# A two-layer LSTM on Trainium2: step 7 of three batches by seven block products, the next batch's input products and ELUs moved around it

## The chip, the cores and the metric

One Trainium2 chip, one core of it. The core has TensorE (PE in the rows, with its weight loads as PEld), VectorE (DVE), ScalarE (ACT), GpSimd (POOL) and SyncE (SP), each with an instruction queue of its own that is worked in order; semaphores order them against each other. The metric is the device time of one execution in microseconds (us), lower is better.

## The reference, cut to what matters

2048 rows of 10 points. Region and poi embeddings and coordinates go through a projection and a convolution over 3 points with ELU, which leaves 8 time steps (t = 0 to 7) of 32 features; the tanh of three further embeddings (27 features) is joined to each. Then two LSTM layers of 256 and three dense layers.

```python
conv = jax.nn.elu(lax.conv_general_dilated(nv, conv_w, (1,), 'VALID', ...) + conv_b)
emb = jnp.tanh(jnp.concatenate([car_tbl[car_idx], week_tbl[week_idx], time_tbl[time_idx]], -1))
x = jnp.concatenate([conv, jnp.broadcast_to(emb[:, None, :], conv.shape[:2] + (27,))], -1)
h = _lstm_layer(x, Wih0, Whh0, bih0, bhh0)
h = _lstm_layer(h, Wih1, Whh1, bih1, bhh1)
return ((h[:, -1, :] @ W1 + b1) @ W2 + b2) @ W3 + b3
```

One LSTM step is `g = x @ Wih.T + h @ Whh.T + bias`, four gates i, f, g, o of it, `c = sig(f) * c + sig(i) * tanh(g)` and `h = sig(o) * tanh(c)`.

## The kernel before, in words

The rows are worked in four batches of 512, and everything lies transposed: 128 partitions of the hidden dimension (two halves j = 0, 1) by 512 rows. A **cell** is one step of one layer: 8 gate tiles of 128x512 ("places": i, g, f, o of j = 0, then of j = 1; 6 at t = 0, which has no f). Every fp32 factor is split into two fp16 parts (hi and lo) and a product takes three matmuls (hi-hi, hi-lo, lo-hi), so a tile of layer 1 takes 12 matmuls and a cell 96 of them with 512 columns. A tile of layer 0 takes one matmul on `x_in` and 6 on h; what the embeddings add (`emb_gates`) is computed once a batch by 8 `emb_product` matmuls and added by DVE (`add_embeddings`).

PSUM holds four banks `acc` and four banks `aux`. Layer 1 at steps 1 to 5 (4 and 5 in the first batch) runs as a **fast cell** (`fast_cell`): a block scheme with seven block products instead of eight, written as 14 products of 12 matmuls with 256 columns. It needs sums and differences of the halves of h, made by DVE and ACT (`t_forms`, `put_t_hi`, `t_low`), copies of partial results by ACT (`part_copy`) and additions by DVE (`part_sums`).

The function `stages` yields the same list of stages to every engine, and each engine issues its own share in that order. Layer 0 runs one step or more ahead of layer 1: `lower` is a cell of layer 0 mixed with the tail of the fast cell before, `upper` is a fast cell mixed with the end of that lower cell, `rest` ends a lower cell, and `cell` is a plain one. Around the change from batch n to n+1 PE works: lower cell t = 7; the convolution of chunk 0 (t = 0 to 3) of the next batch and three `emb_product`; layer 1's plain cell t = 6; three `emb_product`; the next batch's t = 0 (`opening`, 6 matmuls); layer 1's plain cell t = 7 (`ending`) with two `emb_product` in it; the next batch's t = 1 (`opened`); the head; layer 1's t = 0; the transposes and the convolution of chunk 1 (t = 4 to 7); then lower and fast cells in turn.

The ELU of a chunk is made by three ACT functions (`elu_parts`) and then on DVE: a scaling, a reciprocal, a multiplication, an addition, and the two parts `conv_hi` and `conv_lo`. Chunk 0's is one block; chunk 1's is cut into nine pieces (`elu_piece`; 0 the scaling, 1 to 4 the reciprocal in quarters, 5 and 6, 7 `conv_hi`, 8 `conv_lo`) between DVE's other work in the first lower cell (t = 2) and the first fast cell. SP then issues 12 DMAs (`put_chunk`, L561) that move the two parts into `x_in`, once `conv_lo` is written:

```python
                sp.wait_ge(conv_hi_put, chunk_of(n, c) + 1)
                sp.wait_ge(conv_lo_put, chunk_of(n, c) + 1)
                for k in range(TT):
                    t = c * TT + k
                    put_x(sp, t, ..., x_put[0 if t == 0 else c + 1])
```

The lower cell t = 4 has `x_part = 2`: its first matmul waits until all 12 DMAs of chunk 1 have landed (`x_count(2, n)` is `(n + 1) * (3 * TT * DMA)`). POOL gathers the next batch's table rows, paced by waits on tiles that PE finishes (`pace`).

## Time and profile before

| | |
|---|---|
| median of 3 runs (lowest, highest) | 1043.31 us (1042.98, 1043.37) |
| the profiled execution | 1042.38 us, of which the span of its instructions 1040.6 us |
| mean granted TensorE clock | 0.998 |

The span is the time from the first to the last instruction of the profiled execution; the rest of that execution's time lies around it. The granted clock is given as a share of TensorE's full speed.

### The profile page before, as it was taken

What the parts mean: (1) busy time and instruction counts of PE and PEld (TensorE: products, weight loads), DVE (VectorE), ACT (ScalarE), POOL (GpSimd) and SP (SyncE); (2) the same over time, 40 slices, a digit from 0 to 9 for tenths busy, and PEclk for the clock granted to TensorE, in tenths of its full rate; (3) what the DMA queues carried; (4) which work ended last, traced back from release to release, by engine and by line L of the source; (5) the groups of instructions that cost most, each with busy time, mean ns of one, the idle gap of its engine ahead of it and who ended that gap; (6) DMA issues with size and microseconds to landing.
All of it is one profiled execution on the core that took longest, in us unless ns stands there. A gap on an engine that the chain in (4) does not pass through costs nothing. (4 is left out here: it accounts for less than half of the span.)

```text
span 1040.6 us, 15682 instructions
## 1 busy us (share of the span) xinstructions
PE 1020.0 (98%) x6129; PEld 625.9 (60%) x6129; DVE 809.9 (78%) x1135; ACT 666.7 (64%) x1029; POOL 351.3 (34%) x353
## 2 busy tenths in 40 slices
PE   9799999999999999999999999999999999999997
PEld 7444444567445666677445567776544577766645
DVE  5699898886768888777777897777686887878654
ACT  3566445577555777777664777777674577777743
POOL 7651264544241255562342155554433000000000
PEclk9999999999999999999999999999999999999999
DMA  9410100000101010000010010000010100000001
GB/s 259 103 18 1 33 3 3 2 2 2 26 9 41 3 33 3 3 2 2 2 32 11 32 34 3 3 2 2 2 32 1 41 19 14 1 1 1 1 1 41
DMA packets 32092, 21.43 MB, mean 21 GB/s; under 512 B 19629, under 2 KB 25865, under 8 KB 32019
## 3 DMA queue, kind: packets, MB, share of 16 engines
q1 hardware_dynamic: 21223, 19.25, 6.4%
q0 software_dynamic: 9984, 1.12, 3.0%
q8 instruction: 48, 0.79, 0.3%
q14 instruction: 25, 0.20, 0.1%
q10 hardware_dynamic: 812, 0.07, 0.1%
HBM read 9.92 MB, written 4.19 MB: 14 GB/s over the span
## 5 line engine op out<-in xcount | busy, mean ns | idle before, releaser
L1976 PE MATMUL acc<-h_part,wh 128*128 128x512 f16 x1824 | 446.0, 381 | 0.0
L1976 PEld LDWEIGHTS acc<-h_part,wh 128*128 128x128 f16 x1824 | 160.3, 98 | 217.3 <-issue 54.2
L742 POOL DMA_INDIRECT feat<-in_L_rec_region_tbl,region_idx x160 | 171.8, 1074 | 194.3 <-PE acc L1976 107.2
L742 POOL DMA_INDIRECT feat<-in_L_rec_poi_tbl,poi_idx x120 | 132.3, 1102 | 127.5 <-PE acc L1976 69.5
L1386 DVE TENSOR_TENSOR gates<-acc,emb_gates 128x512 f32<-128x512 f32 x239 | 157.2, 683 | 21.9 <-PE acc L1976 19.3
L942 ACT ACTIVATE gates<-gates,gate_bias,unscale 128x512 f32<-128x512 f32 x168 | 128.3, 806 | 66.5 <-DVE gates L1386 66.5
L1967 PE MATMUL acc<-h_part,wh 128*128 128x512 f16 x624 | 148.6, 379 | 0.3
L927 ACT ACTIVATE gates<-acc,gate_bias,unscale 128x512 f32<-128x512 f32 x110 | 82.0, 781 | 82.6 <-PE acc L1976 65.2
L1961 PE MATMUL acc<-x_in,wx 96*128 96x512 f32 x239 | 132.6, 561 | 0.7 <-DVE gates L1386 0.7
L1967 PEld LDWEIGHTS acc<-h_part,wh 128*128 128x128 f16 x624 | 59.8, 98 | 75.5 <-issue 3.6
L2010 PE MATMUL aux<-t_part,w_form 128*128 128x256 f16 x816 | 94.7, 273 | 0.0
L970 ACT ACTIVATE gates<-gates,gate_bias,unscale 128x256 f32<-128x256 f32 x136 | 75.4, 594 | 22.6 <-DVE gates L1629 22.6
L2010 PEld LDWEIGHTS aux<-t_part,w_form 128*128 128x128 f16 x816 | 79.8, 98 | 9.3
L927 ACT ACTIVATE gates<-gates,gate_bias,unscale 128x512 f32<-128x512 f32 x74 | 57.6, 811 | 33.5 <-DVE gates L1386 33.5
L1581 DVE TENSOR_TENSOR h_full<-gates 128x1024 f32<-128x1024 f32 x38 | 46.5, 1223 | 40.6 <-ACT gates L949 40.3
L1961 PEld LDWEIGHTS acc<-x_in,wx 96*128 96x128 f32 x239 | 45.3, 190 | 28.0 <-DVE gates L1386 3.0
L1588 DVE TENSOR_TENSOR h_part<-h_full,h_part 128x1024 f16<-128x1024 f32 x38 | 46.4, 1220 | 15.2 <-ACT h_part L955 15.2
L936 ACT ACTIVATE gates<-cell_c 128x512 f32<-128x512 f32 x50 | 31.3, 626 | 36.2 <-DVE cell_c L1415 25.9
L2010 PE MATMUL acc<-h_part,wh 128*128 128x256 f16 x408 | 47.5, 273 | 4.6 <-ACT acc L1010 4.2
L949 ACT ACTIVATE gates<-cell_c 128x1024 f32<-128x1024 f32 x38 | 40.1, 1056 | 17.8 <-DVE cell_c L1574 17.8
L955 ACT CAST h_part<-h_full 128x1024 f16<-128x1024 f32 x38 | 39.7, 1046 | 16.6 <-DVE h_full L1581 16.5
L2010 PE MATMUL acc<-h_part,w_form 128*128 128x256 f16 x408 | 50.1, 273 | 0.0
(239 smaller groups left out, 1447.9 us busy)
## 6 DMA issues: line engine op xcount, KB each, us to landing
out<-y SPq DMA_DIRECT2D x16, 256.0 KB, 2.1
x_in<-conv_hi SPq DMA_DIRECT2D x56, 64.0 KB, 2.0
feat<-in_L_rec_region_tbl,region_idx POOLq DMA_INDIRECT x160, 5.8
w<-in_L_rec_W SPq DMA_DIRECT2D x4, 512.0 KB, 6.8
w_nat<-in_L_rec_Whh SPq DMA_DIRECT2D x2, 1024.0 KB, 8.9
w<-in_L_rec_W SPq DMA_DIRECT2D x1, 2048.0 KB
feat<-in_L_rec_poi_tbl,poi_idx POOLq DMA_INDIRECT x120
x_in<-conv_lo SPq DMA_DIRECT2D x28, 64.0 KB, 2.0
```

Source lines behind the costliest of these rows:

```text
L742: pool.indirect_dma_start(out, None, tables[k], bass.IndirectOffsetOnAxis(ap=rows, axis=0)).then_inc(landed, DMA)
L927: nc.scalar.activation(gates[layer][:, j, g, :], source, ACT.Tanh if g == GATE_G else ACT.Sigmoid, bias=gate_bias[:, layer, m:m + 1], scal ...
L942: nc.scalar.activation(gates[0][:, j, g, :], gates[0][:, j, g, :], ACT.Tanh if g == GATE_G else ACT.Sigmoid, bias=gate_bias[:, 0, m:m + 1] ...
L949: nc.scalar.activation(gates[layer][:, :, GATE_I, :], cell_c[layer][:, :, :], ACT.Tanh).then_inc(tanh_c_done[layer], HK)
L970: op = nc.scalar.activation(gates[1][:, j, g, cols], source, ACT.Tanh if g == GATE_G else ACT.Sigmoid, bias=gate_bias[:, 1, m:m + 1], scal ...
L1386: nc.vector.tensor_tensor(gates[0][:, j, g, :], source, emb_gates[:, g * HK + j, :], ALU.add).then_inc(gate_sum, 1)
L1581: nc.vector.tensor_tensor(h_full[:, :, :], gates_of(s, GATE_O), gates_of(s, GATE_I), ALU.mult).then_inc(h_full_done[layer], HK)
L1588: nc.vector.tensor_tensor(h_part[layer][:, s.write_slot, LO, :, :], h_full[:, :, :], h_part[layer][:, s.write_slot, HI, :, :], ALU.subtrac ...
L1961: mm = nc.tensor.matmul(bank, wx[:, rows], x_in[:, s.t, :], start=True, stop=s.first)
L1967: mm = nc.tensor.matmul(bank, wh[:, 1, a, c, rows], h_part[0][:, s.write_slot, b, c, :], start=(c == 0 and a == b == HI), stop=(s.first an ...
L1976: mm = nc.tensor.matmul(bank, wh[:, own_w, a, c, rows], h_part[layer][:, s.read_slot, b, c, :], start=False, stop=(c == HK - 1 and a == LO))
L2010: mm = nc.tensor.matmul(bank[:, cols], weights(left, layer, w, g), moving(right, layer, x), start=(opens and a == layer == 0 and w == x == ...
```

## The change

Step 7 of layer 1 in batches 0 to 2 becomes a fast cell. The sums and differences that it needs come from `rest` of the lower cell t = 7 and from the plain cell t = 6, whose last h is finished in the new stage `opening`, which mixes the next batch's t = 0 with this fast cell. The fast cell's tail goes into the next batch's t = 1, now a `lower`. The eight `emb_product` of the next batch stand before place 0, after place 2 and after place 5 of cell t = 6; the next three of them wait until ACT has copied the three before out of `aux`. The opening's places 4 and 5 go to `aux` banks 0 and 2. Chunk 0's ELU is cut into the nine pieces inside `rest`, with ACT's three functions ahead of the rest's own; chunk 1's pieces move from the first lower and fast cell (t = 2 and 1) to the first fast cell (pieces 0 to 4) and the second (5 to 8). The second batch's gathers are spread over tiles that begin one cell later.

```diff
-UNITS7 = LAST7 - FIRST7 + 1
 FIRST_OF_ALL = 4
+UNITS7 = LAST7 - FIRST7 + 2
+UNITS_FIRST = LAST7 - FIRST_OF_ALL + 2
 PAIR_A = slice(0, 4, 2)
 PAIR_B = slice(1, 4, 2)
 
-SPREAD_ORDER = (1, 2, 3, 0, 0, 1)
-SPREAD_AUX = 4
-SPREAD_FREE = (2, 3, 4, 6)
+SPREAD_AUX = {4: 0, 5: 2}
+EMB_AFTER = {2: 1, 5: 2}
...
         low = lower(last_t, end)
+        low[1].feeds = n + 1 if following else None
         yield low
+        if following:
+            yield "conv", n + 1, 0
         yield "rest", low[1]
         if following:
-            yield "conv", n + 1, 0
             yield "emb_gates", n + 1, 0
         upper = cell(base, 1, last_t - 1, bank, (0, base.tiles + tiles))
         upper[1].leaves = following
+        if following:
+            upper[1].embs, upper[1].forms = n + 1, base.fast(last_t)
         yield upper
-        before = (0, base.tiles + tiles)
         if following:
-            yield "emb_gates", n + 1, 1
             after = Base(n + 1, steps, reg)
-            opening = cell(after, 0, 0, bank, (1, base.tile(last_t)))
-            opening[1].left = upper[1]
-            opening[1].spread = True
-            yield opening
-            bank = (bank + 6) % 4
-            before = (0, after.tile(1))
-            ending = cell(base, 1, last_t, bank, before)
-            ending[1].after_spread = after.tiles
-            ending[1].emb = n + 1
-            yield ending
-            opened = cell(after, 0, 1, bank, (1, base.tiles + tiles))
-            opened[1].early, opened[1].forms = True, after.fast(FIRST7)
-            yield opened
+            opening = make_cell(after, 0, 0, bank, (1, base.tile(last_t)), last_t)
+            opening.spread = True
+            ending = make_cell(base, 1, last_t, bank, None, last_t)
+            ending.fast, ending.left = base.fast(last_t), upper[1]
+            yield "opening", ending, opening
+            opened = make_cell(after, 0, 1, bank, (1, base.tiles + tiles), last_t)
+            opened.early, opened.forms = True, after.fast(FIRST7)
+            yield "lower", opened, ending, None
+            yield "rest", opened
...
+                    begun = list(pace(n, [(1, 1)] * (n > 1) + [(0, 3), (1, 2), (0, 4), (1, 3), (0, 5), (1, 4), (0, 6)]))[:-4]
...
-                        if s.emb is not None and s.place(j, g) == 0:
-                            put_emb_gates(s.emb, 2)
+                        if s.embs is not None and s.place(j, g) in EMB_AFTER:
+                            put_emb_gates(s.embs, EMB_AFTER[s.place(j, g)])
...
+            def opening_acts(s, low):
+                steps, sums = s.fast * STEPS7, s.fast * ADDS7
+
+                def snapshot(to, source, step):
+                    act.wait_ge(part_acc, steps + step)
+                    nc.scalar.copy(to, source).then_inc(part_copy, 1)
+
+                gate_act0(low, 0, GATE_I)
+                gate_act0(low, 0, GATE_G)
+                snapshot(B1, A1, 1)
+                snapshot(B2, A2, 2)
+                put_t_hi(s.left)
+                act.wait_ge(h_done[1], ahead + s.half)
+                for bank, pair, step in ((B1, (GATE_I, GATE_G), 3), (B2, (GATE_F, GATE_O), 4)):
+                    act.wait_ge(part_acc, steps + step)
+                    for a, g in enumerate(pair):
+                        quarter(s, 0, g, LEFT, half_bank(bank, a))
+                gate_act0(low, 0, GATE_O)
+                snapshot(gates[1][:, 1, PAIR_A, RIGHT], gate_pair(E1), 5)
+                gate_act0(low, 1, GATE_I)
+                snapshot(gates[1][:, 0, PAIR_A, RIGHT], gate_pair(A1), 6)
+                gate_act0(low, 1, GATE_G)
+                snapshot(gates[1][:, 1, PAIR_B, RIGHT], gate_pair(E2), 7)
+                gate_act0(low, 1, GATE_O)
+                snapshot(gates[1][:, 0, PAIR_B, RIGHT], gate_pair(A2), 9)
...
+                tanh_both(low)
+                act.wait_ge(part_sum, sums + 1)
+                for g in (GATE_I, GATE_G):
+                    quarter(s, 0, g, RIGHT, gates[1][:, 0, g, RIGHT])
+                put_h_hi(low)
...
                 elif kind == "rest":
                     tanh_both(stage[1])
                     put_h_hi(stage[1])
+                    if stage[1].forms is not None and not stage[1].early:
+                        put_t_hi(stage[1])
                 elif kind == "cell":
...
-                    for k, place in enumerate(places[4:]):
+                    for place in places[4:]:
                         add_embeddings(s, *place)
-                        if s.makes_x and k < 3:
-                            elu_piece(chunk_of(s.batch, 1), s.batch, k)
...
             def upper(s, low):
                 def x_piece(piece):
-                    if low.makes_x:
-                        elu_piece(chunk_of(low.batch, 1), low.batch, piece)
-
-                x_piece(3)
+                    if low.makes_x and piece < 5 or low.ends_x and piece >= 5:
+                        elu_piece(low.batch, 1, piece)
+
+                x_piece(0)
+                x_piece(1)
                 both_ig(low)
                 both_fc(low)
                 both_c(low)
                 if s.feeds is not None:
                     split_emb(s.feeds)
-                x_piece(4)
+                x_piece(2)
+                x_piece(5)
+                x_piece(6)
                 both_h(low)
+                x_piece(7)
                 if low.forms is not None:
                     t_forms(low)
                 both_lo(low)
+                x_piece(8)
                 part_sums(s, 0)
                 if low.forms is not None:
                     t_low(low)
                 part_sums(s, 1)
                 part_sums(s, 2)
-                x_piece(5)
-                x_piece(6)
+                x_piece(3)
+                x_piece(4)
                 part_sums(s, 3)
-                x_piece(7)
                 both_ig(s)
-                x_piece(8)
+
+            def opening(s, low):
+                dve.wait_ge(emb_gates_put, (low.batch + 1) * M)
+                places = [(j, g) for j in range(HK) for g in low.gates]
+                for place in places[0:2]:
+                    add_embeddings(low, *place)
+                update_h(s.left, 1, 1)
+                t_forms(s.left)
+                for place in places[2:4]:
+                    add_embeddings(low, *place)
+                t_low(s.left)
+                for place in places[4:6]:
+                    add_embeddings(low, *place)
+                dve.wait_ge(gate_act[0], low.tile + 5)
+                nc.vector.tensor_tensor(cell_c[0][:, :, :], gates_of(low, GATE_I), gates_of(low, GATE_G), ALU.mult
+                                        ).then_inc(c_done[0], HK)
+                part_sums(s, 0)
+                both_h(low)
+                part_sums(s, 1)
+                both_lo(low)
+                part_sums(s, 2)
+                part_sums(s, 3)
+                both_ig(s)
 
             def rest(s):
+                def x_pieces(begin, end):
+                    if s.feeds is not None:
+                        for piece in range(begin, end):
...
+                            elu_piece(s.feeds, 0, piece)
+
                 both_ig(s)
                 both_fc(s)
                 both_c(s)
+                x_pieces(0, 2)
                 both_h(s)
+                if s.forms is not None:
+                    t_forms(s)
                 both_lo(s)
+                x_pieces(2, 5)
+                if s.forms is not None and not s.early:
+                    t_low(s)
+                x_pieces(5, 9)
 
             def add_y(n, begin, end):
...
-                        if s.emb is not None and opens:
-                            pe.wait_ge(emb_gates_put, s.emb * M + EMB_BEFORE[2])
-                            emb_product(s.emb, 2)
+                        if s.embs is not None and place in EMB_AFTER:
+                            part = EMB_AFTER[place]
+                            pe.wait_ge(emb_gates_put, s.embs * M + EMB_BEFORE[part])
...
                 pe.wait_ge(h_done[0], s.half + HK)
-                pe.wait_ge(h_done[1], s.half + ahead)
-                if s.opens7:
+                if s.last:
+                    pe.wait_ge(emb_gates_put, low.batch * M + M)
+                    pe.wait_ge(relu_done, chunk_of(low.batch, 0) + 1)
+                    pe.wait_ge(neg_done, chunk_of(low.batch, 0) + 1)
+                    pe.wait_ge(h_done[1], s.half + ahead - 1)
+                elif s.opens7:
+                    pe.wait_ge(h_done[1], s.half + ahead)
                     pe.wait_ge(turned_put[1], s.batch + 1)
                     pe.wait_ge(relu_done, chunk_of(s.batch, 1) + 1)
                     pe.wait_ge(neg_done, chunk_of(s.batch, 1) + 1)
                 else:
+                    pe.wait_ge(h_done[1], s.half + ahead)
                     pe.wait_ge(gate_act[1], s.tile)
                 product(A1, FIRST_PAIR, A11, B11, True, 1)
                 product(A2, SECOND_PAIR, A11, B11, True)
+                pe.wait_ge(h_done[1], s.half + ahead)
                 pe.wait_ge(part_copy, copies + 1)
                 product(B1, FIRST_PAIR, A12, B21, False, 1)
                 pe.wait_ge(part_copy, copies + 2)
                 product(B2, SECOND_PAIR, A12, B21, False)
-                pe.wait_ge(gate_sum, low.tile + 7)
+                pe.wait_ge(gate_sum, low.tile + (3 if s.last else 7))
...
+                elif kind == "opening":
+                    cell(stage[2])
                     fast_cell(*stage[1:])
```

ACT, around the change of batch; `elu_part` is the ELU, `t_part` the sums of h's halves, `emb_gates` the copies of the `emb_product` tiles out of `aux`. Before, from the end of lower cell t = 7 to the first gates of cell t = 6:

```order
L949 ACTIVATE gates<-cell_c 128x2x512 [waits c_done0]
L955 CAST h_part<-h_full 128x1024 [waits h_full_done0]
L892 ACTIVATE elu_part<-aux,conv_bias_neg 128x512 [waits conv_lo_put,conv_acc]
L894 ACTIVATE elu_part<-aux,conv_bias 128x512
L897 ACTIVATE elu_part<-elu_part 128x512 [waits neg_done]
L910 COPY emb_gates<-aux 128x512 [waits emb_gates_acc] x3
L927 ACTIVATE gates<-acc,gate_bias,unscale 128x512 [waits gate_acc1,h_done1]
```

And after:

```order
L892 ACTIVATE elu_part<-aux,conv_bias_neg 128x512 [waits conv_lo_put,conv_acc]
L894 ACTIVATE elu_part<-aux,conv_bias 128x512
L897 ACTIVATE elu_part<-elu_part 128x512 [waits neg_done]
L949 ACTIVATE gates<-cell_c 128x2x512 [waits c_done0]
L959 CAST h_part<-h_full 128x1024 [waits h_full_done0]
L970 CAST t_part<-t_full 128x1024 [waits t_step0]
L910 COPY emb_gates<-aux 128x512 [waits emb_gates_acc] x3
L927 ACTIVATE gates<-acc,gate_bias,unscale 128x512 [waits gate_acc1,h_done1]
```

The three ELU functions moved ahead of the lower cell's tanh and cast, and a cast of the sums stands between that cast and the first three copies. PE in the same place after, from cell t = 6's third tile to its fourth:

```order
L2038 MATMUL acc<-h_part,wh 128x512 [waits gate_sum]
L2038 MATMUL acc<-h_part,wh 128x512 x5
L2047 MATMUL acc<-h_part,wh 128x512 x6
L1994 MATMUL aux<-emb_in,we 128x512 [waits emb_gates_put]
L1994 MATMUL aux<-emb_in,we 128x512 x2
L2038 MATMUL acc<-h_part,wh 128x512 [waits gate_sum]
L2038 MATMUL acc<-h_part,wh 128x512 x5
L2047 MATMUL acc<-h_part,wh 128x512 x6
```

Before, these three `emb_product` stood behind the cell's eighth tile. DVE in the second fast cell (layer 1, t = 2) after, with layer 0's h of t = 3 as `h_full` and `h_part`; before, this stretch had no ELU rows (`elu_part`, `conv_hi`, `conv_lo`) and those stood one fast cell earlier:

```order
L1611 TENSOR_TENSOR cell_c<-cell_c,ig 128x1024 [waits fc_done0,ig_done0]
L1409 SCALAR_TENSOR_TENSOR elu_part<-elu_part 128x512 [waits elu_step,recip_step]
L1414 TENSOR_TENSOR elu_part<-elu_part 128x512 [waits relu_done,elu_step]
L1618 TENSOR_TENSOR h_full<-gates 128x1024 [waits gate_act0,tanh_c_done0,elu_step]
L1420 CAST conv_hi<-elu_part 128x512 [waits h_full_done0]
L1577 TENSOR_TENSOR t_full<-h_full 128x512 [waits conv_hi_put]
L1580 TENSOR_TENSOR t_full<-h_full,t_full 128x256 [waits t_step0]
L1583 TENSOR_TENSOR t_full<-h_full,t_full 128x256 [waits t_step0]
L1634 TENSOR_TENSOR h_part<-h_full,h_part 128x1024 [waits h_hi_done0]
L1423 TENSOR_TENSOR conv_lo<-elu_part,conv_hi 128x512
L1675 TENSOR_TENSOR gates<-acc,gates 128x2x256 [waits part_copy,part_acc]
```

The last ELU row, `conv_lo`, which releases SP's 12 DMAs, now stands in the fast cell directly ahead of the lower cell t = 4.

## Rows read from the trace of the kernel before

**Rows 1.** The page, busy time and share of the span of PE.

```profile
PE 1020.0 (98%) x6129; PEld 625.9 (60%) x6129; DVE 809.9 (78%) x1135; ACT 666.7 (64%) x1029; POOL 351.3 (34%) x353
```

**Rows 2.** Waits of PE: line <- what released it: us in total, times, longest.

```profile
PE acc L2010 <- ACT acc L1010: 4.2, 6, 0.8
```

**Rows 3.** Timeline of PE, batch 0 to 1: start, duration, instructions [idle before].

```profile
263.96 1.47 PE L1967 MATMUL acc<-h_part,wh 128*128 128x512 f16 x6
...
271.74 1.46 PE L1967 MATMUL acc<-h_part,wh 128*128 128x512 f16 x6
...
284.62 1.04 PE L1915 MATMUL aux<-emb_in,we 128*128 128x512 f32 x3
285.50 1.10 PE L1961 MATMUL acc<-x_in,wx 96*128 96x512 f32 x4
...
287.35 1.47 PE L1967 MATMUL acc<-h_part,wh 128*128 128x512 f16 x6
...
308.38 0.59 PE L1961 MATMUL acc<-x_in,wx 96*128 96x512 f32 x1
```

**Rows 4.** Timeline of PE, lower cell t = 7, and a fast cell without ELU pieces.

```profile
250.00 0.48 PE L1961 MATMUL acc<-x_in,wx 96*128 96x512 f32 x1
...
411.01 2.79 PE L2010 MATMUL aux<-h_part,wh 128*128 128x256 f16 x24
...
421.71 4.09 PE L2010 MATMUL aux<-t_part,w_form 128*128 128x256 f16 x36
425.64 1.47 PE L2010 MATMUL aux<-t_part,wh 128*128 128x256 f16 x12
...
429.49 0.47 PE L1961 MATMUL acc<-x_in,wx 96*128 96x512 f32 x1
```

**Rows 5.** Timeline of ACT, the fast cell t = 5 and the change of batch.

```profile
243.73 0.59 ACT L1030 COPY gates<-aux 128x512 f32<-128x512 f32 x1 [0.17 <-PE aux L2010]
...
267.02 1.06 ACT L949 ACTIVATE gates<-cell_c 128x1024 f32<-128x1024 f32 x1 [2.87 <-DVE cell_c L1574]
...
269.52 1.04 ACT L955 CAST h_part<-h_full 128x1024 f16<-128x1024 f32 x1 [1.44 <-DVE h_full L1581]
...
272.14 1.55 ACT L910 COPY emb_gates<-aux 128x512 f32<-128x512 f32 x3
```

**Rows 6.** Timeline of DVE, `rest` of t = 7, and the fast cell that starts at 411.01.

```profile
268.21 1.22 DVE L1581 TENSOR_TENSOR h_full<-gates 128x1024 f32<-128x1024 f32 x1 [1.28 <-ACT gates L949]
...
418.77 1.22 DVE L1581 TENSOR_TENSOR h_full<-gates 128x1024 f32<-128x1024 f32 x1 [2.90 <-ACT gates L949]
...
421.56 1.22 DVE L1588 TENSOR_TENSOR h_part<-h_full,h_part 128x1024 f16<-128x1024 f32 x1
```

**Rows 7.** Timeline of DVE, the last two ELU pieces of chunk 1.

```profile
366.74 0.42 DVE L1368 CAST conv_hi<-elu_part 128x512 fp32r<-128x512 f32 x1
...
368.38 0.68 DVE L1371 TENSOR_TENSOR conv_lo<-elu_part,conv_hi 128x512 fp32r<-128x512 f32 x1
```

**Rows 8.** Timeline of SP, first and last of 12 issues; DMAs of `x_in`, time to landing.

```profile
369.15 0.52 SPq L561 DMA_DIRECT2D x_in<-conv_hi  x1
...
376.05 0.59 SPq L561 DMA_DIRECT2D x_in<-conv_hi  x1
DMA to landing us min/median/max: 2.0/2.0/2.0
```

**Rows 9.** Start of the kernel: PE's wait, then the windows with granted clock (PEclk).

```profile
35.20 0.60 PE L1889 MATMUL acc<-ident,feat 128*56 128x128 f32 x4 [3.06 <-issue]
37.00:40.00 3.00, 3.00 (x6) 1.41 (x5) 2.53 (x6) 2.84 (x8) 2.39 (x3) 0.52 0.15 9
```

**Rows 10.** Timelines behind the head: DVE's y, ACT's transposed features, PE's convolution.

```profile
328.20 2.48 DVE L1671 TENSOR_TENSOR y<-aux,b_head 128x512 f32<-128x512 f32 x4
...
336.57 0.56 ACT L883 COPY feat_t<-aux 84x512 f32<-84x512 f32 x1
...
337.80 1.02 PE L1909 MATMUL aux<-feat_t,conv_band 84*128 84x512 f32 x2
```

More of the change, by code:

```diff
@@ L121, in fast @@
     def fast(self, t):
-        return self.batch * UNITS7 + (t - FIRST_OF_ALL)
+        before = UNITS_FIRST + (self.batch - 1) * UNITS7 if self.batch else 0
+        first = FIRST7 if self.batch else FIRST_OF_ALL
+        return before + (t if t <= LAST7 else LAST7 + 1) - first
 def plain(v):
@@ L213, in body @@
                     low[1].x_part = 2
+                low[1].ends_x = t == FIRST7 + 1
                 yield low
@@ L1343, in elu, with elu_piece @@
                                         ALU.subtract).then_inc(conv_lo_put, 1)
-            def elu_piece(chunk, n, piece):
+            def elu_piece(n, c, piece):
+                chunk = chunk_of(n, c)
+                free = [(i, x_count(i, n - 1)) for i in (0, 1)] if c == 0 else []
                 if piece == 0:
@@ L1448, in cell @@
                 layer = s.layer
-                if s.first and layer == 0:
-                    sums(s, 0, 0, 2)
-                    if s.left is not None:
-                        update_h(s.left, 1, 1)
-                    sums(s, 0, 2)
-                    update_c(s, layer, 0)
-                    sums(s, 1)
-                    update_c(s, layer, 1)
-                    update_h(s, layer, 0)
-                    update_h(s, layer, 1)
-                elif layer == 0:
+                if layer == 0:
                     update_c(s, layer, 0)
@@ L2044, in fast_cell @@
                 product(A1, FIRST_PAIR, S2, T2, False)
-                pe.wait_ge(gate_sum, low.tile + 8)
+                pe.wait_ge(gate_sum, low.tile + (4 if s.last else 8))
                 product(E2, SECOND_PAIR, S1, T1, True, 1)
```

100 lines of the change are left out of this document (54 added, 46 removed).

## The prediction, made before the changed kernel ran

> **What bounds the kernel now.** I read the page first: PE is busy in 98% of the span [rows 1], so time goes down only by fewer or shorter matmuls, and goes up by every wait of PE. The view of PE's waits comes next: from the second batch on, only one group is left, fast-cell products that wait for ACT's copies, 4.2 us in six waits, two in each of the last three batches [rows 2]. Then I read the timelines of one change of batch (0 to 1; the other two repeat it) and of the fast cells behind it, engine by engine, to see how much spare time each hand-over has. I call T the moment at which PE ends the plain cell t = 6, U the start of the second fast cell, S the start of the next batch's t = 1.
>
> **What the change removes.** Step 7 as a plain cell is 96 matmuls; the equal cell t = 6 takes 284.62 - 263.96 = 20.66 us [rows 3]. As a fast cell it is 14 products; three of them take 425.64 - 421.71 = 3.93 us [rows 4], 1.31 each, 18.34 for 14. That saves **2.3 us** per batch. The two waits for ACT stand in the first and second fast cell of a batch, where DVE had ELU pieces between the additions that ACT waits for. The additions now stand together and the pieces stand where DVE waits anyway; in the third fast cell, with no piece, PE has no such wait in the list. I take all of it, 4.2 / 3 = **1.4 us** per batch; at least half, as the pieces that stay in the second fast cell do not stand ahead of the copies.
>
> **What it adds.** (a) *Embedding products.* After place 2 of cell t = 6, PE must find the first three `emb_product` copied by ACT. PE is there at 271.74 [rows 3]. ACT made these copies from 272.14 to 273.69 [rows 5]. After the change the ELU's three functions, which stood ahead of them, are out of the way, but a cast of the sums of h takes their place: h starts at 268.21 on DVE [rows 6], the sums are done 2.9 later (in the other fast cell h to `h_part` is 421.56 - 418.77 = 2.8 [rows 6]), the cast takes 1.04 like the one at 269.52 [rows 5]: 272.15, and three copies of 1.55 end at 273.65. PE waits 273.75 - 271.74 = **2.0 us**, with 1.7 and 2.3 as bounds. Behind the waiting matmul stands the whole of cell t = 6. The products themselves are moved, not added.
>
> (b) *The sums for step 7.* The fifth product needs the lo part of the sums of layer 1's h. From T: gate and tanh on ACT (two 512-wide functions, about 0.6 each), h, hi and lo on DVE (0.7 + 0.45 + 0.7, as the 512-wide rows [rows 7]), three sums 1.5, cast 1.04, lo 1.22, six or seven hand-overs of 0.1: T + 7.6. PE is there after the opening's 6 matmuls (287.35 - 285.50 = 1.85 [rows 3]) and four products (5.24): T + 7.1. Wait **0.5 us**, bounds 0 and 1.0.
>
> (c) *The order on DVE in `opening`.* Product 12 needs the second partial sum, and DVE makes it behind layer 0's h, which waits for ACT's tanh, which stands behind the fourth copy, which waits for product 9. So from the end of product 9: copy 0.59 and tanh 1.06 [rows 5], h 1.22 [rows 6], sum 0.7, four hand-overs of 0.1, together 4.0. PE has products 10 and 11 in that time, 2.6. Wait **1.3 us**, bounds 0.5 and 1.6.
>
> (d) *The convolution of chunk 1.* Before, DVE ended the head's y at 330.68 [rows 10], 22.3 after S = 308.38 [rows 3]; ACT's copy of the features ended at 337.13 and the convolution started at 337.80, 0.67 later [rows 10]. Now S's cell is a lower cell like that of 250.00 [rows 4], whose h starts 18.2 later at 268.21 [rows 6]; with h 1.2, sums 1.5, lo 1.2 and y 2.5 DVE is free at S + 24.6, 2.3 later. About half of it is made up in layer 1's t = 0, where DVE has waits (an estimate), so 1.2 against 0.67 spare: **0.5 us**, bounds 0 and 1.6.
>
> (e) *Chunk 1's rows.* This is the largest term. `conv_lo` is now written in the second fast cell, directly ahead of the lower cell t = 4, whose first matmul waits for all 12 DMAs. In a fast cell that starts at U = 411.01 [rows 4], h starts at U + 7.76 and `h_part` at U + 10.55 [rows 6]. Pieces 5 and 6 fit into DVE's wait of 2.90 ahead of h. Piece 7 puts 0.46 ahead of the sums, so `h_part` ends at U + 12.2 and `conv_lo` (0.68 [rows 7]) at U + 12.85. SP issues its first DMA 0.09 after `conv_lo` (369.06 and 369.15 [rows 7, 8]), its last 6.90 later, which lands after another 2.0 [rows 8]: U + 21.85. PE is at the lower cell at U + 18.48 (429.49 [rows 4]). Wait **3.4 us**; 2.8 if DVE is ahead, 4.0 if landing counts from the end of the issue. Pieces 7 and 8 also delay the second partial sum by 1.05 and so product 12 by some 0.7, but that lies inside the same 3.4. Before, `conv_lo` ended at 369.06, over 28 us ahead of that cell, so nothing waited for SP's queue.
>
> **What I cost at nothing.** ACT's three ELU functions fit into its wait of 2.87 ahead of the tanh at 267.02 [rows 5]. Chunk 0's pieces on DVE, with the sums between, lie in the waits that `rest` had around h [rows 6]; without that cover it would be 2 to 3 us on cell t = 6's c. The tail of the fast cell in S's cell is what every lower cell has. The opening's places in `aux` change one wait for another. The last gather of the second batch comes one tile later, 1.5 us, once; if its landing were late, 0.3 us in all.
>
> **The sum.** Per batch -2.3 - 1.4 + 2.0 + 0.5 + 1.3 + 0.5 + 3.4 = +4.0 us, three times: +12 us. On the profiled execution's 1042.38 us that is 1054.4; the median of the runs lies 0.9 above it, so the forecast is **1055 us**, 1.1% slower. A measurement of this kernel can tell a change from none at about 0.2%, some 2 us.
>
> **The clock.** PE will sit idle for some 2.7 us ahead of the lower cell t = 4 and 2 us in cell t = 6. At the start of the kernel, PE waited 3.06 us, and in the three us from 37 to 40 the granted clock was 0.52, the lower level of 1.2 GHz, though PE was busy in all of it [rows 9]. Each such fall costs 3 x 0.48 = 1.4 us. Waits of 0.8 us brought none, as the mean of 0.998 shows. The Trainium skill (TensorE: Matmul & The Clock Gate, Part 1: The HAM clock gate) says that the clock is granted by recent activity and falls to half when the engine has been idle; the rows at the kernel's start agree. By that rule a wait of this length could be followed by a slow stretch; that is the second rival.
>
> **The rivals.**
> 1. *The rows land in time (not slower).* If DVE finished `conv_lo` by U + 9.5, the last DMA would land before PE arrives, term (e) would be 0, and the sum +0.6 x 3 = +1.8: 1045 us, within 0.2%. For it: DVE waits 2.90 us ahead of h, so pieces 5 and 6 come early. Against it: pieces 7 and 8 stand behind h, and h hangs on ACT's tanh at U + 7.7. 8%.
> 2. *The clock falls after each of the three long waits.* +1.4 x 3 = 4.3: 1059.5 us. For it the row of the kernel's start, against it that there a second wait and small transposes lay around it. 14%.
> 3. *The copies are there in time.* If ACT made the three copies ahead of PE's fourth tile, (a) falls away: +6, 1049 us. Decided by whether the copies end before 271.7; ACT's queue has tanh and two casts ahead of them. 10%.
> That step 7 would not get shorter at all can be left out: this kernel runs 17 such cells, and their rate stands in the rows.
>
> **How the numbers follow.** Forecast 65%, rivals 8, 14 and 10%; 3% are left for a faster kernel, which needs (a) and (e) both to be absent. The forecast's own range, from its bounds (+2.8 to +5.4 per batch), is 1052 to 1060. With rivals 2 and 3 the range is **1049 to 1061 us**. Slower by over 0.2%: 87%. Within 0.2%: 9% (rival 1, and some of the low end). Faster: 4%.
>
> **What would show it.** In PE's waits after: a matmul of cell t = 6 on `emb_in` that waits about 2 us for ACT's `emb_gates` copies; in step 7's fast cell a wait of 0.5 us ahead of the fifth product and one of 1.3 us for a partial sum of DVE; the first matmul of the lower cell t = 4 waiting about 2.7 us for the DMAs of `x_in`, after 0.7 us ahead of product 12; and no wait for the copies of the first two products. Each three times. Wrong would be: SP's last DMA landing before the fast cell ends (then (e) is mis-timed, by DVE's order); no wait on `emb_in` (then ACT's order); or a granted clock below 1.00 behind the waits (then rival 2).

## The result, and the profile after

| | |
|---|---|
| median of 8 runs after (lowest, highest) | 1059.94 us (1057.74, 1061.23) |
| median of 8 runs before, beside them | 1043.05 us (1042.48, 1043.61) |
| ratio, 95% interval | 1.0159 [1.0148, 1.017] |
| span of the profiled execution (before) | 1059.1 us (1040.6) |
| mean granted TensorE clock (before) | 0.995 (0.998) |

The change makes the kernel 1.6% slower. The time lies in the range given, 4.9 us above the forecast of 1055 and 0.4 from the 1059.5 of rival 2. First the page's row of PE, which answers to [rows 1]:

```profile
PE 1018.6 (96%) x6345; PEld 646.7 (61%) x6345; DVE 820.3 (77%) x1123; ACT 696.8 (66%) x1077; POOL 357.1 (34%) x353
```

The span grew by 18.5 us while PE's busy time fell by 1.4: most of what was added is waiting (the rest, slow matmuls, counts as busy). PE's waits say where. Beside the waits of the kernel's start and end, the list now has these groups (line <- what released it: total, times, longest):

```profile
PE acc L2032 <- DMA x_in<-conv_hi: 8.8, 3, 3.7
PE aux L1994 <- ACT emb_gates L910: 5.3, 3, 1.8
PE aux L2082 <- DVE gates L1675: 4.6, 6, 1.1
...
PE acc L2082 <- DVE t_part L1590: 1.6, 3, 0.5
...
PE aux L1988 <- ACT feat_t L883: 1.3, 3, 0.5
...
PE acc L2032 <- ACT gates L927: 0.5, 3, 0.2
```

In order: term (e), the rows of chunk 1; term (a), the embedding products; term (c) together with the small delay at product 12 in (e); term (b); term (d); and one that I had not named, the opening's fourth product waiting for a bank. The six waits for ACT's copies of [rows 2] are gone. PE's timeline from cell t = 6 to the next batch's t = 1, beside [rows 3]:

```profile
264.97 1.47 PE L2038 MATMUL acc<-h_part,wh 128*128 128x512 f16 x6
...
274.68 0.96 PE L1994 MATMUL aux<-emb_in,we 128*128 128x512 f32 x3 [1.77 <-ACT emb_gates L910]
...
289.96 0.50 PE L2032 MATMUL acc<-x_in,wx 96*128 96x512 f32 x1 [0.17 <-ACT gates L927]
...
290.76 2.80 PE L2082 MATMUL aux<-h_part,wh 128*128 128x256 f16 x24
...
296.71 1.47 PE L2082 MATMUL acc<-t_part,w_form 128*128 128x256 f16 x12 [0.53 <-DVE t_part L1590]
...
301.94 4.09 PE L2082 MATMUL aux<-t_part,w_form 128*128 128x256 f16 x36
307.13 1.48 PE L2082 MATMUL aux<-t_part,wh 128*128 128x256 f16 x12 [1.10 <-DVE gates L1675]
...
311.00 0.48 PE L2032 MATMUL acc<-x_in,wx 96*128 96x512 f32 x1
```

Read two things here. The new fast cell starts at 290.76 and ends at 311.00, 20.24 us for a cell that took 20.66 as a plain one: the two waits in it take nearly all of the gain. And a wait costs more than the list says: three products from 301.94 take 3.93 [rows 4], so product 12 was due at 305.87 and starts at 307.13, 1.26 late for a listed wait of 1.10. The other 0.16 is the end of the pipeline that the next instruction usually overlaps.

The lower cell t = 4 of the second batch, and the granted clock (the column behind POOL) in windows of 2 us from it on:

```profile
399.71 1.47 PE L2082 MATMUL aux<-t_part,wh 128*128 128x256 f16 x12
403.79 0.50 PE L2032 MATMUL acc<-x_in,wx 96*128 96x512 f32 x1 [2.61 <-DMA x_in<-conv_hi]
...
406.04 2.77 PE L2047 MATMUL acc<-h_part,wh 128*128 128x512 f16 x6
```

```profile
403.00:405.00 2.00, 1.21 (x5) 0.60 (x6) 0.12 (x1) 0.00 (x0) 0.00 (x0) 1.00 0.19 29
405.00:407.00 2.00, 2.00 (x7) 0.80 (x6) 1.15 (x2) 0.42 (x1) 0.91 (x1) 0.56 0.00 0
407.00:409.00 2.00, 2.00 (x7) 0.82 (x6) 0.83 (x2) 1.45 (x2) 0.03 (x1) 0.58 0.03 1
```

Six matmuls take 2.77 there, and 1.47 elsewhere. The clock was at its lower level of 1.2 GHz for part of two windows: 2 x (0.44 + 0.42) = 1.7 us lost. The starts of the rows agree: from this cell's first matmul to the next fast cell it is 417.89 - 403.79 = 14.10 us, in the kernel before 441.89 - 429.49 = 12.40. The same stands behind the x_in wait of the fourth batch, but not behind that of the third, though it was the longest (3.67 us). So rival 2, the clock's fall, happened in two of three places, and the sign that the prediction named for it, a clock below 1.00 behind the waits, is there.

### The profile page after: what moved, and what is told of

It reads as the page before. It is cut to its first block, busy times and chain, and to the rows that moved or that the text cites. A ratio compares the mean times of both kernels' runs of the same rounds, so it can differ in the third digit from the quotient of the medians.

```text
span 1059.1 us, 16203 instructions
## 1 busy us (share of the span) xinstructions
PE 1018.6 (96%) x6345; PEld 646.7 (61%) x6345; DVE 820.3 (77%) x1123; ACT 696.8 (66%) x1077; POOL 357.1 (34%) x353
## 4 chain that ended last, share of the span: by engine, by line
PE 57%; DVE 20%; ACT 8%; issue 6%; POOL 3%; DMA 3%; SPq 2%; ACTq 0%; DVEq 0%; POOLq 0%
PE acc L2047 20%; PE aux L2082 13%; PE acc L2082 12%; PE acc L2038 5%; ACT gates L942 3%; DVE gates L1438 3%; PE acc L2032 3%; DVE h_full L1618 3%; POOL feat L742 2%; DVE h_part L1634 2%; SPq L561 2%; DMA feat<-in_L_rec_region_tbl,region_idx 2%; DVE t_part L1590 1%; DVE t_full L1577 1%; ACT gates L949 1%
## 5 line engine op out<-in xcount | busy, mean ns | idle before, releaser
L2047 PE MATMUL acc<-h_part,wh 128*128 128x512 f16 x1680 | 414.0, 383 | 0.0
L2047 PEld LDWEIGHTS acc<-h_part,wh 128*128 128x128 f16 x1680 | 146.8, 98 | 202.2 <-issue 56.7
L942 ACT ACTIVATE gates<-gates,gate_bias,unscale 128x512 f32<-128x512 f32 x210 | 160.0, 806 | 82.5 <-DVE gates L1438 82.2
L1438 DVE TENSOR_TENSOR gates<-acc,emb_gates 128x512 f32<-128x512 f32 x236 | 154.6, 684 | 35.0 <-PE acc L2047 33.0
L2038 PE MATMUL acc<-h_part,wh 128*128 128x512 f16 x480 | 113.5, 379 | 0.0
L2082 PE MATMUL aux<-t_part,w_form 128*128 128x256 f16 x960 | 111.3, 273 | 0.0
L974 ACT ACTIVATE gates<-gates,gate_bias,unscale 128x256 f32<-128x256 f32 x160 | 88.4, 593 | 27.1 <-DVE gates L1675 27.1
L2082 PEld LDWEIGHTS aux<-t_part,w_form 128*128 128x128 f16 x960 | 93.8, 98 | 11.0
L927 ACT ACTIVATE gates<-acc,gate_bias,unscale 128x512 f32<-128x512 f32 x86 | 64.0, 777 | 49.5 <-PE acc L2047 48.0
L1618 DVE TENSOR_TENSOR h_full<-gates 128x1024 f32<-128x1024 f32 x47 | 57.5, 1223 | 43.9 <-ACT gates L949 43.6
L2038 PEld LDWEIGHTS acc<-h_part,wh 128*128 128x128 f16 x480 | 46.0, 98 | 57.5 <-issue 4.4
L2082 PE MATMUL aux<-t_part,wh 128*128 128x256 f16 x480 | 59.0, 273 | 4.6 <-DVE gates L1675 4.6
L2082 PE MATMUL acc<-t_part,w_form 128*128 128x256 f16 x480 | 58.9, 273 | 1.6 <-DVE t_part L1590 1.6
```

The lines of the kernel that those rows point to most:

```text
L927: nc.scalar.activation(gates[layer][:, j, g, :], source, ACT.Tanh if g == GATE_G else ACT.Sigmoid, bias=gate_bias[:, layer, m:m + 1], scal ...
L942: nc.scalar.activation(gates[0][:, j, g, :], gates[0][:, j, g, :], ACT.Tanh if g == GATE_G else ACT.Sigmoid, bias=gate_bias[:, 0, m:m + 1] ...
L974: op = nc.scalar.activation(gates[1][:, j, g, cols], source, ACT.Tanh if g == GATE_G else ACT.Sigmoid, bias=gate_bias[:, 1, m:m + 1], scal ...
L1438: nc.vector.tensor_tensor(gates[0][:, j, g, :], source, emb_gates[:, g * HK + j, :], ALU.add).then_inc(gate_sum, 1)
L1618: op = nc.vector.tensor_tensor(h_full[:, :, :], gates_of(s, GATE_O), gates_of(s, GATE_I), ALU.mult)
L2038: mm = nc.tensor.matmul(bank, wh[:, 1, a, c, rows], h_part[0][:, s.write_slot, b, c, :], start=(c == 0 and a == b == HI), stop=(s.first an ...
```

## The experiments

Each kernel was timed in turns with the kernel before on the same chip, whose median was 1042.8 to 1043.1. The changed kernel was not timed again beside them, so a difference from it lies across sessions, and the kernel before moved by 0.3 us between them. Each edit is of the changed kernel, but for two that are named.

**1. The rows of x_in.** Three kernels take this wait away in different ways. The first does chunk 1's last pieces in the first fast cell again:

```diff
-                    if low.makes_x and piece < 5 or low.ends_x and piece >= 5:
+                    if low.makes_x:
...
                 part_sums(s, 3)
                 both_ig(s)
+                for piece in range(5, 9):
+                    x_piece(piece)
```

> The changed kernel with pieces 5 to 8 of chunk 1's ELU put back into the first fast cell, behind its last work on DVE. My theory: the wait of the lower cell t = 4 for the rows of x_in (8.8 us in three) and the wait at product 12 of the second fast cell (0.43 each) go, and with them the falls of the granted clock behind that wait (two of three in the profile, some 1.7 us each): 1059.9 - 8.8 - 1.3 - 3.4 = 1046.5 us, granted clock 0.998 as before. If the clock falls come from another place than this wait, 1050. The rival, that the rows are late in any case because SP's queue or the gathers hold them, gives 1060.

Measured 1051.37 us (ratio 1.0087 [1.0073, 1.01]), 8.6 below the changed kernel, not 13.4. The wait for x_in and the slow clock are gone, but PE has two new ones, each three times:

```profile
380.02 0.49 PE L2030 MATMUL acc<-x_in,wx 96*128 96x512 f32 x1 [1.09 <-DVE gates L1438]
...
385.19 2.78 PE L2080 MATMUL acc<-h_part,wh 128*128 128x256 f16 x24 [0.74 <-ACT acc L1014]
```

DVE shows why: the pieces stand in a row where it has no spare time, ahead of the tail's c and the first addition for the lower cell (L1438):

```profile
368.61 0.69 DVE L1409 SCALAR_TENSOR_TENSOR elu_part<-elu_part 128x512 f32<-128x512 f32 x1
...
370.52 0.69 DVE L1423 TENSOR_TENSOR conv_lo<-elu_part,conv_hi 128x512 fp32r<-128x512 f32 x1
371.13 1.22 DVE L1604 TENSOR_TENSOR cell_c<-gates,cell_c 128x1024 f32<-128x1024 f32 x1
372.26 0.68 DVE L1438 TENSOR_TENSOR gates<-acc,emb_gates 128x512 f32<-128x512 f32 x1
```

Pieces 5 to 8 hold DVE for 2.6 us there, and the lower cell's first addition stands behind them. My theory of the cause held; my cure gave 1.09 + 0.74 per batch back. The second kernel leaves the pieces where the change put them and makes the wait smaller (t = 4's own three DMAs count on a semaphore of their own):

```diff
-                          slice(0, NCOL), x_put[0 if t == 0 else c + 1])
+                          slice(0, NCOL), x_put[0 if t == 0 else 3 if t == TT else c + 1])
...
-                if t + 1 == FIRST_OF_ALL:
-                    low[1].x_part = 2
+                if t + 1 >= FIRST_OF_ALL:
+                    low[1].x_part = 3 if t + 1 == FIRST_OF_ALL else 2
```

> The changed kernel, pieces where the change put them, but lower cell t = 4 waits for the three DMAs of its own rows alone and the cell t = 5 for the nine others. My theory: the wait is SP's issue time of twelve DMAs in a row; three are issued and landed about 3.8 us behind conv_lo, at U + 16.7, before PE arrives at U + 18.5. The wait goes, the 0.43 at product 12 stays: 1059.9 - 8.8 - 3.4 = 1047.7 us, 1.3 above the kernel with the pieces moved. If conv_lo itself is too late for any DMA, a wait of 1 to 3 us stays each time: 1051 to 1060.

Measured 1047.2 us (1.0039 [1.0026, 1.0053]), no wait for x_in in the list, mean clock 0.998. So conv_lo in the second fast cell is early enough for the rows that are needed first; it was the queue of twelve issues that was late. The twelve DMAs run here as they did, and with no wait of PE the clock does not fall. The third moves two lines on DVE:

```diff
                 x_piece(5)
                 x_piece(6)
-                both_h(low)
                 x_piece(7)
+                x_piece(8)
+                both_h(low)
...
                 both_lo(low)
-                x_piece(8)
```

> The changed kernel with pieces 7 and 8 (conv_hi and conv_lo) ahead of layer 0's h in the second fast cell, instead of behind it. In the changed kernel DVE waited 1.65 us there for ACT's tanh after piece 6; the two pieces take 0.46 + 0.72 = 1.18. My theory: they fit, conv_lo ends 5.6 us earlier, the last of the twelve DMAs lands about 2.4 us ahead of PE, and neither the wait for x_in (8.8), nor that of 0.43 at product 12, nor a fall of the clock is left: 1059.9 - 8.8 - 1.3 - 3.4 = 1046.4 us. If h is held by the pieces, 0.3 to 1 us comes back at product 5 or 12 each time: 1047 to 1050.

Measured 1045.67 us (1.0027 [1.0018, 1.0037]). DVE of the changed kernel first, then of this one:

```profile
387.28 0.69 DVE L1414 TENSOR_TENSOR elu_part<-elu_part 128x512 f32<-128x512 f32 x1
389.62 1.23 DVE L1618 TENSOR_TENSOR h_full<-gates 128x1024 f32<-128x1024 f32 x1 [1.65 <-ACT gates L949]
...
394.00 0.69 DVE L1423 TENSOR_TENSOR conv_lo<-elu_part,conv_hi 128x512 fp32r<-128x512 f32 x1
```

```profile
386.04 0.69 DVE L1414 TENSOR_TENSOR elu_part<-elu_part 128x512 f32<-128x512 f32 x1
386.76 0.43 DVE L1420 CAST conv_hi<-elu_part 128x512 fp32r<-128x512 f32 x1
387.23 0.69 DVE L1423 TENSOR_TENSOR conv_lo<-elu_part,conv_hi 128x512 fp32r<-128x512 f32 x1
388.38 1.23 DVE L1618 TENSOR_TENSOR h_full<-gates 128x1024 f32<-128x1024 f32 x1 [0.46 <-ACT gates L949]
```

The wait of 1.65 ahead of h shrinks to 0.46 and takes in both pieces. conv_lo ends at 387.92 instead of 394.69, h is no later, and SP's last issue starts at 395.50, 3.6 ahead of PE's first matmul of that cell (399.10).

**2. The clock.** If idleness of PE brought the clock down, work in the wait must keep it up:

```diff
+                if s.x_part == 2 and tail is not None:
+                    after_fast(tail, 0)
+                    for _ in range(9):
+                        nc.tensor.matmul(acc[:, s.bank(0, s.gates[0]), :], wx[:, 0:P], x_in[:, s.t - 1, :],
+                                         start=True, stop=True)
                 if s.x_part is not None:
                     pe.wait_ge(x_put[s.x_part], x_count(s.x_part, s.batch))
```

> The changed kernel with nine extra matmuls of 96x512 (0.27 us each, 2.5 in all, into the bank that place 0 then overwrites; they add work and change no result) ahead of the lower cell t = 4's wait for x_in. If the granted clock falls because PE is idle there, the falls go and the wait's end stays where it is: 1059.9 - 3.4 = 1056.5 us, clock 0.998. If the slow rows behind the wait have another cause, 1060 and the same windows near 0.56.

Measured 1056.9 us (1.014 [1.0124, 1.0155]), 3.0 below the changed kernel, though the two intervals overlap, so the time alone does not settle it. The rows of the place say more:

```profile
400.53 2.34 PE L2013 MATMUL acc<-x_in,wx 96*128 96x512 f32 x9
403.38 0.49 PE L2037 MATMUL acc<-x_in,wx 96*128 96x512 f32 x1 [0.50 <-DMA x_in<-conv_hi]
403.72 1.47 PE L2052 MATMUL acc<-h_part,wh 128*128 128x512 f16 x6
```

The cell starts as late as it did, since the rows have not come, but the six matmuls take 1.47 again. None of the three places has a fall, and the mean clock is 1.000. Three places are few: at 13 falls in 18 (counted below) none in three would come by chance about once in fifty times. The other runs fit: this kernel's four have a clock of 0.996 to 1.000, the changed kernel's ten 0.992 to 0.997. So it is PE's idleness that brings the falls, and useless work in a wait takes them away.

**3. The embedding products.** ACT makes the three copies ahead of `rest`:

```diff
+        if following:
+            yield "emb_gates", n + 1, 0
         yield "rest", low[1]
-        if following:
-            yield "emb_gates", n + 1, 0
```

> The changed kernel with ACT's first three emb_gates copies put ahead of the tanh and the two casts of rest. My theory: PE's wait of 1.77 in cell t = 6 goes three times, 5.3 us: 1054.6. The tanh comes some 0.6 later, which has 10 us of slack on PE. The rival, that the wait only moves to the products after place 5 or to the sums for step 7, gives 1058 to 1060.

Measured 1055.94 us (1.0119 [1.0104, 1.0135]). All three waits of 1.77 are gone from the list and none took their place. In this profile the clock fell behind all three x_in waits, once for twice as long (four windows of 2 us from 646 on at 0.78, 0.50, 0.50 and 0.51), mean clock 0.991; that can hide part of the gain, which shows as 4.0 and not as 5.3. Two kernels without falls show it in full: `three` (point 6) is `x_early` with this edit and the first of point 4, which only moves a wait, and takes 1045.64 against 1051.37, 5.7 less.

**4. The second sum in the opening.** First DVE's order, then ACT's:

```diff
                 part_sums(s, 0)
-                both_h(low)
                 part_sums(s, 1)
+                both_h(low)
                 both_lo(low)
```

> The changed kernel with DVE's second partial sum of step 7 put ahead of layer 0's h in the opening. My theory: the wait of 1.10 at product 12 goes three times, 3.3 us: 1056.6. The rival, that layer 0's h is late instead and holds the next batch's t = 1, gives 1059 to 1061.

Measured 1058.93 us (1.0158 [1.0144, 1.0172]), not told apart from the changed kernel by its interval, and its profile says why:

```profile
305.35 1.47 PE L2082 MATMUL aux<-t_part,wh 128*128 128x256 f16 x12
...
309.21 1.48 PE L2082 MATMUL aux<-t_part,wh 128*128 128x256 f16 x12 [1.08 <-DVE gates L1675]
```

Product 12 no longer waits, product 14 does, by the same amount: it needs the third sum, which now stands behind layer 0's h and its lo part. Neither theory had that; the cell ends where it ended. The late thing was h, and h is late because ACT makes its tanh behind a copy that waits for product 9:

```diff
-                snapshot(gates[1][:, 0, PAIR_B, RIGHT], gate_pair(A2), 9)
                 tanh_both(low)
+                snapshot(gates[1][:, 0, PAIR_B, RIGHT], gate_pair(A2), 9)
```

> The changed kernel with ACT's tanh of layer 0's c put ahead of the copy that waits for product 9, in the opening. The kernel with the second sum ahead of h only moved the wait of 1.1 from product 12 to product 14. My theory: ACT waited 1.32 us ahead of that copy, the tanh takes 1.06 and its input is there; h then comes 1.9 us earlier, both sums are in time and the wait is gone: 1059.9 - 3.3 = 1056.6 us. If the copy gets late by the tanh, the wait moves to the product behind product 9 or 10: 1058 to 1061.

ACT of the changed kernel first, then of this one:

```profile
303.45 0.58 ACT L1053 COPY gates<-aux 128x512 f32<-128x512 f32 x1 [1.32 <-PE aux L2082]
```

```profile
302.97 1.06 ACT L949 ACTIVATE gates<-cell_c 128x1024 f32<-128x1024 f32 x1
304.18 0.59 ACT L1053 COPY gates<-aux 128x512 f32<-128x512 f32 x1 [0.15 <-PE aux L2082]
```

The tanh fits into what had been a wait of 1.32; the copy still waits 0.15 for PE. All three waits of 1.10 are gone: from product 5 to the convolution of chunk 1 it is 340.37 - 297.43 = 42.94 us, in the changed kernel 340.91 - 296.71 = 44.20. The time, 1058.33 us (1.0135 [1.0116, 1.0154]), shows half of the expected 3.3 and is not told apart from the changed kernel's by its interval. Its four runs spread from 1054.38 (mean clock 0.997) to 1060.13 (0.990), and the profile has three falls of the clock, one of them long, which can hide the gain: the changed kernel's fastest run had a clock of 0.997 too and took 1057.74, 3.4 more.

**5. The parts one by one from the kernel before.** The kernel before with only the change's places for chunk 1's pieces; of the kernel before, the core of it is

```diff
-                    if low.makes_x:
+                    if low.makes_x and piece < 5 or low.ends_x and piece >= 5:
...
+                x_piece(5)
+                x_piece(6)
                 both_h(low)
+                x_piece(7)
...
                 both_lo(low)
+                x_piece(8)
```

> The kernel before with only the change's places for chunk 1's ELU pieces (0 to 4 in the first fast cell, 5 to 8 in the second); step 7 stays plain. My theory: -1.4 for the waits for ACT's copies, +2.8 and +0.4 for the rows and product 12, three times, is +5.4, and up to 1.7 for each fall of the clock: 1048.5 to 1053 us. If the waits for the rows came from the rest of the change, 1039.

Measured 1053.28 us (1.0102 [1.0086, 1.0117]). The waits of [rows 2] are gone and these are there, three times each, with two falls of the clock behind them:

```profile
PE acc L1964 <- DMA x_in<-conv_hi: 8.2, 3, 3.1
...
PE aux L2013 <- DVE gates L1629: 1.3, 3, 0.4
```

So the x_in term needs nothing of step 7's new form: moving the pieces alone makes the kernel before 1% slower. With the two lines of `x_ahead_h` added to it:

> The kernel before with chunk 1's pieces 0 to 4 in the first fast cell as in the change, and 5 to 8 all ahead of layer 0's h in the second; step 7 stays plain. This is the term of -1.4 per batch alone, with the late rows taken away: 1042.8 - 4.2 = 1038.6 us. If the six waits for ACT's copies come back elsewhere, 1042 to 1043.

Measured 1038.19 us (0.9956 [0.9942, 0.9969]): 4.6 us faster than before, the gain of -1.4 per batch alone. The gathers' pace was the last part:

```diff
-                    begun = list(pace(n, [(1, 1)] * (n > 1) + [(0, 3), (1, 2), (0, 4), (1, 3), (0, 5), (1, 4), (0, 6)]))[:-4]
+                    begun = list(pace(n, [(1, 1), (0, 3), (1, 2), (0, 4), (1, 3), (0, 5), (1, 4), (0, 6)]))[:-4]
```

> The changed kernel with the second batch's gathers paced as before. I costed this edit at nothing: 1060, within 0.3. If the gathers make the one wait for rows longer (3.67 against 2.6), 1 us less.

Measured 1060.6 us (1.0169 [1.0155, 1.0183]), and its third batch waits 3.65 us for x_in as the changed kernel's did. The edit moves only the gathers for the second batch, which run during the first, and their pace does nothing.

**6. Together.** First three edits, those of `x_early`, `emb_first` and `sum2_first`:

> The changed kernel with three of the edits together: pieces 5 to 8 in the first fast cell, the first emb_gates copies ahead of rest on ACT, the second partial sum ahead of layer 0's h on DVE. My theory, that the terms add: 1059.9 - 13.5 - 5.3 - 3.3 = 1037.8 us, below the kernel before by 5. If one delay hides another, 1040 to 1045.

Measured 1045.64 us (1.0029 [1.0018, 1.0039]). One of the three cures had only moved a wait and another had brought new ones, so this missed by 8. Then the ones that had not, with the convolution moved behind place 2 of its cell:

```diff
-                        if s.makes_x and place == 1:
+                        if s.makes_x and place == 2:
```

> The changed kernel with pieces 7 and 8 ahead of h, the first emb_gates copies ahead of rest, the tanh ahead of the copy of product 9, and the convolution of chunk 1 after place 2 instead of place 1 of its lower cell. If the terms add: 1046.4 - 5.3 - 3.3 - 1.3 = 1036.5 us, 6 below the kernel before. If a removed wait comes back elsewhere as it did with the pieces in the first fast cell, 1039 to 1043.

Measured **1034.14 us** (1033.72 to 1034.43; ratio 0.9916 [0.9903, 0.993]): 25.8 us below the changed kernel and 0.8% below the kernel before. Of the waits that the change had brought, these are left:

```profile
PE acc L2082 <- DVE t_part L1590: 1.6, 3, 0.5
...
PE acc L2032 <- ACT gates L927: 0.5, 3, 0.2
```

It differs from `before_ahead_h`, timed beside it, by -4.05 us or -1.35 per batch. The gain lies at the change of batch: from the convolution of chunk 0 to the head PE takes 319.39 - 262.89 = 56.50 us, against 320.61 - 262.31 = 58.30 in `before_ahead_h`. That is -1.8 per batch, near the -2.3 and +0.5 of the prediction for the new step 7 and its fifth product. Of the 1.4 in three batches that are missing, 0.6 stood ahead of the first change of batch; the rest was not traced.

## Why the prediction was right or wrong, step by step

The direction came out as worked out, and so did every wait that was named, each three times at its place. The sum was too small.

| term per batch | predicted | measured (as the rows give it) |
|---|---|---|
| step 7 by 14 products | -2.3 | 20.24 - 0.69 - 1.26 = 18.29 against 20.66: -2.4 |
| waits for ACT's copies | -1.4 | -4.6 / 3 = -1.5 (`before_ahead_h`; interval -2.0 to -1.1) |
| (a) embedding products | +2.0 | wait of 1.77; 2.0 by PE's row starts |
| (b) sums for step 7 | +0.5 | wait of 0.53 |
| (c) DVE's order in the opening | +1.3 | wait of 1.10; 1.3 by the row starts |
| (d) convolution of chunk 1 | +0.5 | wait of 0.44 to 0.46; 0.6 by the row starts |
| (e) chunk 1's rows | +3.4 | waits of 0.43 and 2.61, 3.67, 2.56 |
| opening's fourth product | 0 | wait of 0.17 |
| granted clock | 0 (rival 2: +1.4) | 1.7 for each of two falls in three |

**What bounds it** held: PE is never replaced as the bound, and every edit that took a wait from PE without making another lowered the median (`tanh_first` within its interval only).

**(a)** held with its cause: ACT's rows in the new order, beside [rows 5].

```profile
268.04 1.06 ACT L949 ACTIVATE gates<-cell_c 128x1024 f32<-128x1024 f32 x1 [1.20 <-DVE cell_c L1611]
270.54 1.04 ACT L959 CAST h_part<-h_full 128x1024 f16<-128x1024 f32 x1 [1.44 <-DVE h_full L1618]
272.13 1.04 ACT L970 CAST t_part<-t_full 128x1024 f16<-128x1024 f32 x1 [0.55 <-DVE t_full L1583]
273.08 1.55 ACT L910 COPY emb_gates<-aux 128x512 f32<-128x512 f32 x3
```

The tanh starts 3.07 behind the cell's start (264.97), before 3.06, so the ELU's three functions ahead of it did cost nothing. The cast of the sums, as foreseen, is what the copies stand behind; with the copies ahead of it the wait was gone, and the stretch from the convolution of chunk 0 to the head was 2.0 us shorter (57.76 in `emb_first`, 59.79 here). One addition in the prediction is off by 0.05, with no effect: 272.15 and 1.55 are 273.70, not 273.65. Rival 3 fails at the same rows.

**(e)** held in mechanism, and the estimate of its clockwork was close: the second fast cell starts at 381.79, and conv_lo ends 12.90 later (predicted 12.85). In the third batch it was mis-sized: I took SP's issues to go at the pace of [rows 8], and there one pair took twice as long:

```profile
645.18 0.59 SPq L561 DMA_DIRECT2D x_in<-conv_lo  x1
645.82 2.38 SPq L561 DMA_DIRECT2D x_in<-conv_hi  x2
648.24 0.59 SPq L561 DMA_DIRECT2D x_in<-conv_lo  x1
```

The other pairs in this trace take 1.22 to 1.24. That is 1.1 us, once per execution, and no accident of this one: the same pair of the third batch takes 1.70 to 2.38 in the profiles of `emb_first`, `sum2_first`, `fill`, `pace`, `tanh_first` and `x4_own` too. Why stays open. POOL's gathers run beside it, but at the same offset in the second batch as well, where no pair is slow, and `pace` changed only gathers that were over by then. Rival 1 was wrong for this kernel because of two pieces behind h, and two lines make it true: `x_ahead_h`.

**The clock** is the step that failed, by size. I gave its fall behind the waits 14% and 1.4 us each, and took 1.00 for the sum. The profiled execution took 1060.9 us, 6.5 above the sum's 1054.4. Three points that PE passes in every batch, the convolution of chunk 0, the head and the convolution of chunk 1, show where the 6.5 lie. Before (the third is 337.80 in [rows 10]), then after:

```profile
262.41 1.02 PE L1909 MATMUL aux<-feat_t,conv_band 84*128 84x512 f32 x2
...
320.70 5.95 PE L2291 MATMUL aux<-w_head,h_last 128*128 128x512 f32 x24
```

```profile
263.43 1.02 PE L1988 MATMUL aux<-feat_t,conv_band 84*128 84x512 f32 x2
...
323.22 5.95 PE L2370 MATMUL aux<-w_head,h_last 128*128 128x512 f32 x24
...
340.91 1.13 PE L1988 MATMUL aux<-feat_t,conv_band 84*128 84x512 f32 x2 [0.44 <-ACT feat_t L883]
```

- From the first point to the second it is 58.29 us before and 59.79 after, +1.5 in each of the three batches. That is what step 7 with (a), (b) and (c) was added up to, so the opening's fourth product, a bank that I had costed at nothing, is balanced within this stretch.
- From the second to the third it is +0.6, where (d) had 0.5: 0.3 in all.
- From the third to the next batch's first point (in the last batch, to the last head) it is +3.9, +3.3 and +4.0, where the copies and (e) had +2.0: 5.2 too much in all. Two falls of the clock are 3.4 of it, SP's slow pair is 1.1, and 0.7, some 0.2 in each batch, was not traced to an instruction.
- The last 1.0 stands ahead of the first point, in the first batch. In the other profiles that point lies between 261.84 and 264.14, so whether the change adds anything there stays open.

So the terms of waiting were right to within 0.3 us in each stretch, except for the slow pair, and the clock was the one large cost that the sum had at nothing. With `fill` the median is 3.0 lower, which fits its 3.4. The forecast's own range, 1052 to 1060, holds the median by 0.06 us, and that is luck: its sum left the clock out, and the range is narrower than the terms' bounds taken together (+1.3 to +7.5 per batch), for which I gave no reason. The upper end of 1061 was there for rival 2.

The Trainium skill (TensorE: Matmul & The Clock Gate, HAM oscillation — how this bites in real kernels) says that a wait for a transfer can put the gate back to half rate, so that the compute behind it starts cold. The rows agree that it can: 13 of 18 such waits here.

## What to carry to other kernels

When a piece of work is moved for its own sake, ask at once what its last instruction releases: here a 0.7 us subtraction released a queue of twelve DMA issues, 9 us long, and a wait of 1.7 us that the same engine had a little earlier was the right place for it. A wait that is cured by swapping two instructions is cured only if the thing that was late comes earlier; look for the engine that waits ahead of it and put the work into that wait. And price an idle TensorE by its wait plus a share of a clock fall, and read gains of a few us only from kernels whose clock is the same.

## What the runs showed of the hardware

Over six kernels that keep the x_in wait (the changed one, `emb_first`, `sum2_first`, `before_pieces`, `pace`, `tanh_first`) PE was idle for 2.5 to 3.7 us in 18 places, and the granted clock fell to its lower level, 1.2 GHz, in or behind 13 of them. The length of the wait does not decide it: 3.67 brought none in the changed kernel, 2.55 did in `tanh_first`. In no profile did it fall behind the 24 waits of 1.77. Most falls cost 1.7 us; two (in `emb_first` and `tanh_first`) lasted twice as long:

```profile
648.39 2.78 PE L2047 MATMUL acc<-h_part,wh 128*128 128x512 f16 x6
...
651.40 2.73 PE L2047 MATMUL acc<-h_part,wh 128*128 128x512 f16 x6
```

These are PE's rows of `emb_first` behind its second wait: two tiles at half rate. The spread of the runs is no sign of such falls by itself: the changed kernel's runs lie 3.5 us apart and those of `all_four` 0.7, but those of `pace`, which has the waits, 1.7, and those of `x_ahead_h`, which has none, 2.5.
